# Moving the rank mask to GpSimd, one score tile for counting and copying, and new banks and buffers for the front and the experts

### Which function is being tuned?

```python
x = L0_attn_x                                   # (8, 512, 128)
x = x + L0_attn(layernorm(x))                   # 16 heads, q and k of 8 + 32 features
x = x + L0_ffn(layernorm(x))                    # gates from token 0, x + weighted
x = x + L1_attn(layernorm(x))                   # 8 heads, sparse
x = x + L1_ffn(layernorm(x))                    # 8 experts, 128 slots each, hidden 688

# L1_attn
k = max(int(S * 0.1), 1)                        # 51
scores = jnp.einsum('bhqd,bhkd->bhqk', Q, K) * scale
thr = jax.lax.top_k(scores, k)[0][..., k - 1:k]
masked = jnp.where(scores >= thr, scores, -jnp.inf)
probs = jax.nn.softmax(masked, axis=-1)
attn = jnp.einsum('bhqk,bhkd->bhqd', probs, V)

# L1_ffn
expert_inputs = jnp.einsum('GSEC,GSM->EGCM', dispatch, x)
hidden = jax.nn.gelu(expert_inputs @ w0) * (expert_inputs @ w1)
expert_outputs = hidden @ wo
out = jnp.einsum('EGCM,GSEC->GSM', expert_outputs, combine)
```

### Which lines change?

The mask of the ranked tiles goes from VectorE (one pass, scores above the trial become 0) to GpSimd (two passes, scores above the trial have 2^60 subtracted), with four working tiles in a tensor of their own in place of two. The second count of a tile reads the same bank as the copy for ranking. The front's dense tiles get an arena of their own and the front uses bank 3 alone; the first attention has banks 0 and 1 for scores and 2 for averages; the experts use banks 6 and 7, and their output too. Expert weights have two slots in place of three, and the two halves of a slot (w0 and w1, wo) are loaded and waited for apart. The front's key and query projections become separate steps on that bank. ORDER is new for every engine.

```diff
-STREAM = 3
+STREAM = 2
...
-        "m3 h1*2 m3*2 h1 m3*2 h1*2 m3*3 h1*2 m3*2 h1*2 m3*4 h1 m3*5 h1 m3*5 h1*2 m3*2 h1 m3*5 h1 m3*5 h1 m3*3 "
...
+        "h1*4 m3 h1*2 m3 h1*2 m3 h1*2 p0 h1*2 p0 h1*2 p0 h1*3 m3 h1*2 m2*3 m3 h1*2 m2*2 h1*2 m2 p0 m2 h1*3 "
...
-        out[n] = (*step, [(filled + i) % 3 for i in range(fill)])
+        out[n] = (*step, [(filled + i) % (2 if maxima else 3) for i in range(fill)])
...
-    def counts(r, g):
-
-        return [("count", r, i) for i in range(g * GRP, (g + 1) * GRP)] + [("next", r, g)] * (r == 0)
-
-    out, rest = [("first", 0, 0)] + counts(0, 0), []
-    for r in range(2):
-        for g in range(1 - r, TI // GRP):
-            rest += counts(r, g)
-    per = -(-len(rest) // (TI // 2))
+    def counts(g):
+
+        return [("count", 0, i) for i in range(g * GRP, (g + 1) * GRP)] + [("next", 0, g)]
+
+    out, rest = [("first", 0, 0)] + counts(0), []
+    for g in range(1, TI // GRP):
+        rest += counts(g)
     for i in range(0, TI, 2):
         out.append(("rank", 0, i))
-        out += rest[:per]
-        rest = rest[per:]
+        out += rest[:3]
+        rest = rest[3:]
     return out
...
+        front_work = sb("front_work", [128, 3904])
+        dense0 = front_work[:, 0:3072].bitcast(F16).rearrange("p (w i t) -> p w i t", w=2, t=S)
         probs0 = front_arena[:, 8192:12288].rearrange("p (w t) -> p w t", w=RING)
...
-        work = back_arena[:, 5120:6144].rearrange("p (w t) -> p w t", w=2)
+        work = ranks[:, 0:2048].rearrange("p (w t) -> p w t", w=4)
...
+            def load_up(n):
                 e, slot = n % E1, n % STREAM
-                ready = stream[slot]
+                ready = up_loaded[slot]
+                for dst, src in ((w0[:, slot, 0:FH], a["L1_ffn_w0_kernel"][e]),
+                                 (w1[:, slot, 0:FH], a["L1_ffn_w1_kernel"][e])):
+                    sp.dma_start(dst, src).then_inc(ready.sem, ready.dma())
+
+            def load_down(n):
+                e, slot = n % E1, n % STREAM
+                ready = down_loaded[slot]
                 for dst, src in (
-                        (w0[:, slot, 0:FH], a["L1_ffn_w0_kernel"][e]), (w1[:, slot, 0:FH], a["L1_ffn_w1_kernel"][e]),
                         (wo[:, slot, 0:FC - 1, :], a["L1_ffn_wo_kernel"][e, 0:128 * (FC - 1), :]
...
+                        sp.wait_ge(gate_up.sem, gate_up.at(b, 2 * e + 2))
+                        load_up(n + STREAM)
+                    yield
+                    if n + STREAM < B * E1:
                         sp.wait_ge(ye_psum.sem, ye_psum.at(b, e + 1))
-                        load_expert(n + STREAM)
+                        load_down(n + STREAM)
...
+                for what, r, i in steps_rank:
+                    if what == "rank":
+                        yield
+                        pool.wait_ge(trial_ready.sem, trial_ready.at(b, 2 + i // GRP))
+                        for j in (i, i + 1):
+                            pool.wait_ge(rank_copied.sem, rank_copied.at(b, j + 1))
+                            if j >= 4:
+                                pool.wait_ge(rank_done.sem, rank_done.at(b, j - 3))
+                            pool.tensor_scalar(work[:, j % 4, :], ranked[:, j % 4, :], trial[:, 1, j:j + 1], -FAR,
+                                               ALU.is_gt, ALU.mult).then_inc(beyond.sem, beyond.one())
+                        for j in (i, i + 1):
+                            pool.wait_ge(beyond.sem, beyond.at(b, j + 1))
+                            pool.tensor_tensor(work[:, j % 4, :], work[:, j % 4, :], ranked[:, j % 4, :], ALU.add
+                                               ).then_inc(rank_masked.sem, rank_masked.one())
...
-                if b:
-                    attended(b - 1)
+                if b >= 2:
+                    pe.wait_ge(var1_ready.sem, var1_ready.at(b - 1, 0))
                 turn(xn[2], xnT_psum[2], 3)
...
-                    if i >= 2:
-                        pe.wait_ge(lo0.sem, lo0.at(b, i - 1))
-                    pe.matmul(bank(2 + i % 2), w, xnT[2][:], start=True, stop=True).then_inc(proj0.sem, proj0.one())
-                yield
-                pe.wait_ge(lo0.sem, lo0.at(b, len(ws) - 1))
-                by_tokens(2 + len(ws) % 2, xnT[2], wv0[:], proj0)
+                    if i >= 1:
+                        pe.wait_ge(lo0.sem, lo0.at(b, i))
+                    pe.matmul(bank(3), w, xnT[2][:], start=True, stop=True).then_inc(proj0.sem, proj0.one())
...
-                if b >= 3:
-                    pe.wait_ge(out_ready.sem, out_ready.at(b - 3, 1))
+                if b:
+                    attended(b - 1)
...
-                            mm = pe.matmul(PS[32 * j:32 * j + 32, 3, :], vaug0[:, kt, 4 * g + j, :],
+                            mm = pe.matmul(PS[32 * j:32 * j + 32, 2, :], vaug0[:, kt, 4 * g + j, :],
...
-                        free[n % 2] = (counted, count_tile.count)
+                        free[n % 2] = (counted, count_tile.count + rank_tile.count)
                         n += 1
                     elif what == "rank":
                         for j in (i, i + 1):
                             if n % 2 in free:
                                 pe.wait_ge(free[n % 2][0].sem, free[n % 2][1])
                             score_rows(j, 4 + n % 2).then_inc(rank_tile.sem, rank_tile.one())
-                            free[n % 2] = (rank_copied, rank_tile.count)
+                            free[n % 2] = (counted, count_tile.count + rank_tile.count)
...
-                    for weights, freed, ready, to in ((w0, gelu_ready, up_psum, 0), (w1, hid_ready, gate_up, 1)):
+                        pe.wait_ge(up_loaded[slot].sem, 32 * ((E1 * b + e) // STREAM + 1))
+                    for weights, freed, ready, to in ((w0, gelu_ready, up_psum, 6), (w1, hid_ready, gate_up, 7)):
...
+                def count(at, r, i):
+                    n = counted.count
+                    if n >= 2:
+                        act.wait_ge(counted.sem, n - 1)
+                    act.activation(junk[:, n % 2, :], bank(4 + at % 2), ACT.Sign, bias=ntrial[:, r, i:i + 1],
+                                   accum_out=signs[:, r, i:i + 1]).then_inc(counted.sem, counted.one())
...
                             act.activation(ranked[:, j % 4, :], bank(4 + seen % 2), ACT.Identity
                                            ).then_inc(rank_copied.sem, rank_copied.one())
+                            count(seen, 1, j)
...
-                        if j >= 2:
-                            dve.wait_ge(rank_done.sem, rank_done.at(b, j - 1))
-                        dve.scalar_tensor_tensor(work[:, j % 2, :], ranked[:, j % 4, :], trial[:, 1, j:j + 1],
-                                                 ranked[:, j % 4, :], ALU.is_le, ALU.mult
-                                                 ).then_inc(rank_masked.sem, rank_masked.one())
+                        dve.wait_ge(rank_masked.sem, rank_masked.at(b, j + 1))
+                        used(j, dve.max(below[:, j, 0:8], work[:, j % 4, :]))
                     for j in pair:
                         yield
-                        dve.wait_ge(rank_masked.sem, rank_masked.at(b, j + 1))
-                        used(j, dve.max(below[:, j, 0:8], work[:, j % 2, :]))
+                        dve.wait_ge(dve_step.sem, last[j])
+                        used(j, dve.match_replace(work[:, j % 4, :], below[:, j, 0:8], work[:, j % 4, :], -3.0e38))
                     for j in pair:
                         yield
                         dve.wait_ge(dve_step.sem, last[j])
-                        used(j, dve.match_replace(work[:, j % 2, :], below[:, j, 0:8], work[:, j % 2, :], -3.0e38))
-                    for j in pair:
-                        yield
-                        dve.wait_ge(dve_step.sem, last[j])
-                        dve.max(below[:, j, 8:16], work[:, j % 2, :]).then_inc(rank_done.sem, rank_done.one())
+                        dve.max(below[:, j, 8:16], work[:, j % 4, :]).then_inc(rank_done.sem, rank_done.one())
```

More of the change, by code:

```diff
@@ L40 @@
 RING = 8
+FAR = 2.0 ** 60
 WINDOW = 16
@@ L238, in two_layers @@
         back_arena = sb("back_arena", [128, 15360])
+        ranks = sb("ranks", [128, 2048])
         late_arena = sb("late_arena", [128, 1536])
@@ L320, in two_layers @@
         k0s = front_arena[:, 4096:8192].bitcast(F16).rearrange("p (h t) -> p h t", h=H0)
-        dense0 = front_arena[:, 8192:11264].bitcast(F16).rearrange("p (w i t) -> p w i t", w=2, t=S)
+        front_work = sb("front_work", [128, 3904])
+        dense0 = front_work[:, 0:3072].bitcast(F16).rearrange("p (w i t) -> p w i t", w=2, t=S)
         probs0 = front_arena[:, 8192:12288].rearrange("p (w t) -> p w t", w=RING)
[L324 to L329, removed]
+        dense1 = front_work[:, 0:1536].bitcast(BF16).rearrange("p (w i t) -> p w i t", w=2, t=S)
+        full1 = front_work[:, 1536:2560].rearrange("p (w t) -> p w t", w=2)
+        rest1 = front_work[:, 2560:3584].rearrange("p (w t) -> p w t", w=2)
```

(79 more changed lines are left out.)

53 lines of the change are left out of this document (23 added, 30 removed), and 39 rows, old and new, of the table ORDER.

### Where does the old version spend its time?

The page is one execution under the profiler, slowest core; times in us unless marked ns, Lnnn a source line. Parts: engine busy times, 40 slices in busy tenths (PEclk is TensorE's granted clock), DMA queues, the critical chain, the costliest instruction groups (busy, mean ns, idle before and its releaser), DMA issues. The chain is left out here.

```text
span 2364.1 us, 27232 instructions
## 1 busy us (share of the span) xinstructions
PE 1754.3 (74%) x8288; PEld 826.3 (35%) x8288; DVE 1877.4 (79%) x4281; ACT 1222.6 (52%) x2609; POOL 115.8 (5%) x146
## 2 busy tenths in 40 slices
PE   2564774878778787878778787878778786767658
PEld 1121121122642246222642256223643255215327
DVE  1535799799887988799887989899987988598662
ACT  1240773467625674467625673467625673466222
POOL 0001000100010000100010000100000000000000
PEclk8695885888879897897878898988877887768779
DMA  5424114010652036110552046100642022202103
GB/s 105 79 50 72 18 33 75 13 20 1 150 111 28 1 106 136 28 20 1 150 111 28 1 110 149 22 9 9 171 77 28 1 72 92 27 1 90 60 0 95
DMA packets 145924, 138.77 MB, mean 59 GB/s; under 512 B 13207, under 2 KB 129255, under 8 KB 145767
## 3 DMA queue, kind: packets, MB, share of 16 engines
q1 hardware_dynamic: 145774, 136.99, 27.0%
HBM read 115.39 MB, written 21.04 MB: 58 GB/s over the span
## 5 line engine op out<-in xcount | busy, mean ns | idle before, releaser
L1296 DVE TENSOR_REDUCE mx<-PS 128x1 f32<-128x512 f32 x512 | 337.3, 682 | 109.8 <-PE PS L763 107.7
L858 PE MATMUL PS<-back_arena 96*128 96x512 bf16 x768 | 318.5, 451 | 141.8 <-ACT back_arena L1137 94.9
L1137 ACT ACTIVATE back_arena<-PS,ntrial 128x512 bf16<-128x512 f32 x512 | 350.6, 696 | 95.3 <-PE PS L858 53.4
L1070 ACT ACTIVATE front_arena<-PS 128x512 f32<-128x512 f32 x512 | 290.9, 616 | 142.3 <-PE PS L775 139.1
L763 PE MATMUL PS<-front_arena 120*128 120x512 f16 x512 | 232.7, 467 | 84.6 <-DMA front_arena<-parts 57.2
L1157 ACT ACTIVATE back_arena<-PS 128x512 f32<-128x512 f32 x256 | 149.1, 597 | 274.6 <-PE PS L922 273.7
L1015 PE MATMUL PS<-xeT,w 128*128 128x128 f32 x1536 | 226.0, 301 | 30.0 <-DVE late_arena L1646 22.8
L775 PE MATMUL PS<-front_arena 121*128 121x512 f16 x512 | 206.7, 429 | 42.5 <-DVE mx L1296 25.2
L1545 DVE SCALAR_TENSOR_TENSOR back_arena<-PS,back_arena 128x512 f32<-128x512 f32 x256 | 167.6, 687 | 84.2 <-ACT back_arena L1157 83.5
L1015 PEld LDWEIGHTS PS<-xeT,w 128*128 128x128 f32 x1536 | 210.2, 212 | 53.6 <-DVE late_arena L1646 25.9
L858 PEld LDWEIGHTS PS<-back_arena 96*128 96x128 bf16 x768 | 75.7, 104 | 380.7 <-ACT back_arena L1137 204.0
(11 more groups left out here) (236 smaller groups left out, 2269.4 us busy)
## 6 DMA issues: line engine op xcount, KB each, us to landing
w<-in_L_ffn_w_kernel SPq DMA_DIRECT2D x128, 344.0 KB, 3.6
front_arena<-parts SPq DMA_DIRECT2D x48, 512.0 KB
wo<-in_L_ffn_wo_kernel SPq DMA_DIRECT2D x64, 320.0 KB, 4.1
parts<-front_arena SPq DMA_DIRECT2D x24, 768.0 KB, 5.3
back_arena<-parts SPq DMA_DIRECT2D x96, 128.0 KB, 6.3
front_arena<-parts SPq DMA_DIRECT2D x48, 128.0 KB
xin<-in_L_attn_x SPq DMA_DIRECT2D x8, 256.0 KB, 15.9
out<-xres SPq DMA_DIRECT2D x8, 256.0 KB, 3.6
```

The costliest lines, as they stand in the source:

```text
L858: return pe.matmul(bank(to), q1s[0:K1, h, qt * 128:(qt + 1) * 128], k1s[0:K1, h, :], start=True, stop=True)
L1070: act.activation(probs0[:, w % RING, :], bank(to[0]), ACT.Exp, scale=SCALE0).then_inc(prob0.sem, prob0.one())
L1137: act.activation(junk[:, n % 2, :], bank(4 + seen % 2), ACT.Sign, bias=ntrial[:, r, i:i + 1], accum_out=signs[:, r, i:i + 1]).then_inc(cou ...
L1296: dve.tensor_reduce(mx0[:, g:g + 1], bank(to[0]), AX.X, ALU.max).then_inc(tile_maxed.sem, tile_maxed.one())
```

### How fast was the old version?

| | before |
|---|---|
| median time | 2,356.55 us |
| profiled execution, its own time | 2,365.86 us |
| its span | 2,364.1 us |
| TensorE busy | 1,754.3 us (74%), 8,288 matmuls |
| VectorE busy | 1,877.4 us (79%), 4,281 instructions |
| ScalarE busy | 1,222.6 us (52%), 2,609 instructions |
| GpSimd busy | 115.8 us (5%), 146 instructions |
| mean granted TensorE clock | 0.827 of full speed |

### What did the forecast say?

VectorE was taken to set the pace, with bank waits adding 33 us per repetition; 182 us from seven repetitions plus about 25 from filling and draining gave about 2,150 us, predicted as 2,145, range 2,050 to 2,250.

### What happened to the run time?

Slower: a run takes 2.9% more time than it did.

The changed kernel takes 2,431.01 us (median of 4 runs, 2,426.29 to 2,436.44); beside it the kernel before took 2,357.95 us. The ratio is 1.0291, with a 95% interval from 1.0265 to 1.0317: 2.9% slower, where 9% faster was forecast. The profiled execution's span is 2,424.6 us, at a mean granted clock of 0.846 of full speed (0.827 before), so the clock is not what made it slower.

A forecast was written before the change was run, and what follows sets the result against it.

The forecast's parts named there:

- The sum: Whole kernel: seven repetitions save 182 us, filling and draining about 25 more; 2,356 - 207 is about 2,150 us.
- VectorE's saving: Ranking masks on VectorE: 256 masks of 743 ns leave the pacing engine, 181.9 us in all.
- the 23 us saved on it: VectorE, per sequence: masks removed from the pacing engine, given as 22.7 us.
- The seven repetitions: Software pipeline over eight sequences: seven repetitions, each going from 267 to about 240 us, save 7 x 26 = 182 us.
- GpSimd's one-input pass: Mask on GpSimd: taken as no longer than 1,271 ns; 32 tiles at most 81 us per repetition, a pair about 5.
- the way to the other side: GpSimd slows VectorE's two-input passes, TensorE stalls on the front's bank: repetition about 275 us, kernel 2,410; slower had chance 0.09.
- the idle time near 30 us: VectorE, per repetition: idle time kept near 30 us despite fewer banks and slots, giving a repetition of about 240 us.
- ScalarE's work: ScalarE, whole kernel: its work was claimed to stay the same, with no change in time.
- Filling and draining: Pipeline's start and end: about 25 us saved, because fewer ranking steps lag by three sequences.
- The 256 matmuls: Counting and ranking on TensorE: a third of 768 score matmuls goes, 106 us of TensorE, 13 per sequence.
- Weight loading with two slots: Expert weights: two slots, named without a size among the things standing against the opened overlap.

### Why was the prediction wrong?

The main cause, by the runs: moving the mask to GpSimd gained nothing, and the rest of the change (new banks, buffers and order, and the score tile shared by count and copy) cost 70 us in all. With the mask put back on VectorE and all else as changed, the kernel took 2,427.6 us, the same as the changed kernel's 2,431.0 us, against 2,359.9 us for the kernel before. Without any mask it took 2,359.5 us. So the mask costs 68 us on VectorE and 72 us on GpSimd.

The sum ended at 2,150 us, 281 us below the 2,431 us measured. Taken one after another, the runs put some 114 us of this on VectorE's saving (68 us where 182 were counted), 95 on the rest of the change (70 us lost where 25 were to be saved) and 72 on GpSimd's passes, for which the sum had nothing. Taken in another order the parts could differ.

- **VectorE was taken to set the pace, so that the 23 us saved on it would shorten each repetition by as much or a little more (26 us), seven times.** This was the largest error in the sum. VectorE's busy share of 88% in a repetition was read as the limit itself. With its masks cut to 16 columns in the kernel before, VectorE lost 129 us of busy time and the kernel only 66 us. In the new layout 166 us of busy time (1,877.8 against 1,712.1) were worth 68 us, 0.4 for one. The rest comes back as idle time of VectorE: 33 us per repetition before, 50 in the changed kernel. TensorE was busy 215 to 219 of 267 us besides, and the two hand each other tiles in a fixed order. At 0.4 to 0.5 for one, taking 182 us off VectorE is worth some 75 to 90 us. The seven repetitions were a second slip: by the ends of the sequences only five of the seven distances are full repetitions, the last two being 218 and 145 us long in the kernel before.

- **GpSimd's one-input pass was taken to last no longer than its two-input pass, so that a pair of tiles takes 5 us.** The row of the two-input pass was right (1,271 forecast, 1,289 ns measured), but the one-input pass with a comparison and a product took 2,024 ns and a pair 6.6 us, so that 32 tiles cost 106 us per repetition and not 81. The Trainium skill, page "GPSIMD Engine Reference", section "Engine selection", calls one-input work on GpSimd roughly line-rate. This trace shows otherwise for this form, with 2,024 ns against the 1,289 ns of the two-input pass. With one operation in that pass (1,589 ns) the kernel took 2,403.9 us, 27 us less, so this term counts, but it is not the main one.

- **That GpSimd's passes slow VectorE stood only as the way to the other side, with no part in the sum.** It happened. With GpSimd running the same two passes on data that nobody waits for, the kernel took 2,423.3 us against 2,359.5 us without them: 64 of the 72 us. In the trace of the changed kernel, VectorE and GpSimd while a combine tile is built (start, us, engine, line):

```profile
1067.88 2.09 POOL L703 TENSOR_SCALAR ranks<-back_arena,trial 128x512 f32<-128x512 f32 x1
...
1068.97 0.54 DVE L1662 TENSOR_SCALAR back_arena<-iotas,rs 128x512 f32<-128x512 f32 x1
...
1069.42 0.83 DVE L1664 TENSOR_SCALAR back_arena<-iotas,rs 128x512 f32<-128x512 f32 x1
...
1070.05 2.99 POOL L707 TENSOR_TENSOR ranks<-ranks,back_arena 128x512 f32<-128x512 f32 x2
...
1070.28 1.63 DVE L1666 TENSOR_TENSOR back_arena<-back_arena 128x512 f32<-128x512 f32 x1
...
1071.95 1.38 DVE L1670 TENSOR_SCALAR back_arena<-back_arena 128x512 f32<-128x512 f32 x1
```

  The sum of two tiles, 692 ns by itself in the kernel before, takes 1.63 us inside GpSimd's two-input pass, and the comparison after it 1.38 in place of 0.43 us. TensorE's transposes wait for that sum, 57.5 us over the span against 27.5 before; with the mask back on VectorE they wait 40.0 us, so part of the growth comes with the new layout. VectorE's maximum and replacement passes over the ranked tiles did not change (684 and 679 ns). The Trainium skill, page "SBUF — State Buffer", section "Who interferes with whom", says that VectorE shares one pair of memory ports with GpSimd and that its instructions with two inputs in SBUF, and its faster two-port modes, contend there, while others don't. The trace agrees as far as it goes: the sum with two inputs grew (0.69 to 1.63 us) and the maxima did not; whether the passes over one tensor and a column ran in a two-port mode it does not show. The inverse roots that VectorE waits for also stand behind the passes in GpSimd's queue, so not all of the 64 us is memory.

- **The banks and arenas were to open overlap, with the idle time near 30 us as before.** The first attention does now overlap with the experts and the front, but it has two banks for scores in place of three. TensorE's waits for its maxima and exponents rose from 78.8 to 161.6 us, and with the mask back on VectorE they were 180 us. Exponents over half the columns, which give a bank back 0.2 us sooner, brought the changed kernel to 2,391.1 us, 40 us less, and did nothing that can be told to the kernel before (2,356.3 against 2,357.6 us). Moving a sixteenth of the bytes in the reload of that attention's queries and keys was worth 18 us. These two point to the first attention for the larger part of the 70 us, but they were run one at a time, and the cause within it stays open. Two banks in place of three is one candidate, but the kernel before was not run with two. The table loads of the next point are another. What the front's single bank and the order itself cost was not separated either; TensorE's wait for the normalized rows at the start of the front, 71.4 us against 12.8, is a sign of them.

- **ScalarE's work was to stay the same.** It grew by 76.5 us, and the instructions that were added are 72 table loads of 1.28 us. In the kernel before, ScalarE turned between the first attention's exponents and the experts' GELU 11 times; now that the two stages overlap it does so 95 times, and 36 loads come directly between an exponent and a GELU, 24 the other way round. Of the 84.2 us that TensorE waits for exponents, 32.5 us fall while ScalarE is at such a load. The loads are as many with the mask back on VectorE, and with exponents over half the columns 31.6 of the 63.9 us that are left fall on them. So the overlap that was counted as a gain has a price on ScalarE; what it is worth in time, no run shows.

- **Filling and draining were to save about 25 us.** Filling costs 30 us: the first sequence ended at 710 us, before at 680 us. Without any mask it still ended at 686 us, with the shared score tile. From the end of the sixth sequence to that of the eighth it is 362 us in both kernels, so draining saved nothing. For filling the forecast was wrong in sign.

- **What held.** The 256 matmuls did go (TensorE's busy time in a repetition fell from 218.8 to 205.1 us), but the kernel with this saving and the mask on VectorE was not faster than the one before. Weight loading with two slots is in no large wait of TensorE in the trace.

### What carries over to other kernels?

An engine at 88% in a repetition is not yet the limit: before a saving is counted one for one, make its work artificially small in the old kernel and measure, which here gave 0.5. Work moved to GpSimd has two prices, its own time and what it does to VectorE's passes with two inputs or over a tensor and a column; run it once on data that nobody reads to see the second one. A bank given to a new overlap is a bank taken from another stage, and the waits of the matmul that refills it, before and after, show where to look; what it is worth takes a run of its own, since here 63 us of waits taken away were worth 18 us. When two stages with different functions on ScalarE are made to overlap, count the table loads before and after: here 40 became 112.

### What did the runs show of the hardware?

On GpSimd a pass of 128x512 with one tensor and a column as operands took 2,024 ns with two operations and 1,589 ns with one, while the sum of two tensors of that size took 1,289 ns. VectorE's passes with two tensors from SBUF grew from 693 to as much as 1,635 ns beside GpSimd, and its passes over one tensor and a column from 541 to between 1,200 and 1,500 ns in the worst cases, though some ran untouched inside GpSimd's first pass, as the 0.54 us in the fence above. Maximum, replacement and reduction passes of VectorE did not change. A table load on ScalarE took 1,283 ns, and letting exponents and GELU alternate raised their number from 40 to 112.
